# Reordering the last steps of an attention stage: projection before largest values, transposes and loads at other steps, unread products before the next stage

**Profile.** The page is one execution under the profiler, slowest core; times in us unless marked ns, Lnnn a source line. Parts: engine busy times, 40 slices in busy tenths (PEclk is TensorE's granted clock), DMA queues, the critical chain, the costliest instruction groups (busy, mean ns, idle before and its releaser), DMA issues. The chain is left out here.

```text
span 2300.8 us, 31167 instructions
## 1 busy us (share of the span) xinstructions
PE 2198.7 (96%) x12037; PEld 970.2 (42%) x12037; DVE 1692.0 (74%) x1696; ACT 1331.0 (58%) x1299; POOL 710.2 (31%) x655
## 2 busy tenths in 40 slices
PE   6998999999989899999999999999997899999999
PEld 3543333333323344444444444444443344444444
DVE  7757998998966676455433798888888787778773
ACT  3446666666644223223322887878786777777772
POOL 3645766675744211001100454444443000000000
PEclk9999999999999999999999999999999899999999
DMA  6454778787867677888775898778785465565552
GB/s 195 108 122 128 185 189 177 190 187 180 182 140 180 183 225 250 252 256 279 248 222 201 281 338 303 278 289 301 281 294 228 184 238 222 226 237 205 204 213 92
DMA packets 287190, 500.14 MB, mean 217 GB/s; under 512 B 187980, under 2 KB 190284, under 8 KB 250172
## 3 DMA queue, kind: packets, MB, share of 16 engines
q1 hardware_dynamic: 287036, 498.10, 68.8%
HBM read 247.75 MB, written 186.58 MB: 189 GB/s over the span
## 5 line engine op out<-in xcount | busy, mean ns | idle before, releaser
L1708 PE MATMUL banks<-XB,W 128*128 128x512 f16 x2304 | 500.3, 380 | 2.3 <-ACT XB L1734 2.3
L1708 PE MATMUL banks<-XB,WT 128*128 128x512 f16 x2304 | 497.4, 379 | 0.0
L2178 PE MATMUL banks<-W,OH 128*128 128x512 f16 x2256 | 488.9, 380 | 2.6 <-DVE OH L2284 2.6
L1728 ACT ACTIVATE OB<-banks,uns 128x512 f32<-128x512 f32 x384 | 255.8, 684 | 394.7 <-PE banks L1708 392.1
L1708 PEld LDWEIGHTS banks<-XB,W 128*128 128x128 f16 x2304 | 226.0, 98 | 276.2 <-issue 5.3
L1708 PEld LDWEIGHTS banks<-XB,WT 128*128 128x128 f16 x2304 | 225.4, 98 | 271.8
L2178 PEld LDWEIGHTS banks<-W,OH 128*128 128x128 f16 x2256 | 221.0, 98 | 270.3 <-DVE OH L2284 3.1
L2000 POOL TENSOR_TENSOR PR<-GS,OB 128x2048 f32<-128x2048 f32 x46 | 220.7, 4798 | 257.4 <-ACT OB L1728 247.5
L1817 DVE TENSOR_REDUCE amx<-OB 128x1 f32<-128x2048 f32 x48 | 109.7, 2285 | 239.9 <-ACT OB L1728 239.9
L762 PE MATMUL banks<-XC,AH 128*128 128x512 f16 x768 | 179.3, 385 | 5.2 <-POOL AH L1520 3.5
L703 PE MATMUL banks<-XD,WQ 128*128 128x512 f16 x768 | 177.0, 380 | 2.2 <-ACT QE L1008 0.8
(11 more groups left out here) (274 smaller groups left out, 2892.4 us busy)
## 6 DMA issues: line engine op xcount, KB each, us to landing
g_s<-OB SPq DMA_DIRECT2D x48, 1024.0 KB, 6.3
GL<-g_s SPq DMA_DIRECT2D x48, 1024.0 KB, 7.6
up_s<-OB SPq DMA_DIRECT2D x48, 1024.0 KB, 4.9
XA<-up_s SPq DMA_DIRECT2D x32, 1024.0 KB, 9.3
gq_s<-GQ SPq DMA_DIRECT2D x48, 512.0 KB, 4.7
XD<-gq_s SPq DMA_DIRECT2D x48, 512.0 KB, 6.7
XA<-in_x SPq DMA_DIRECT2D x16, 1024.0 KB, 6.3
QW<-QE SPq DMA_DIRECT2D x128, 128.0 KB, 3.1
```

Source lines behind the costliest of these rows:

```text
L1708: t = e.matmul(pk[:].rearrange("p (j t) -> p j t", j=4), WT[w][:, ot, wa, kk, :], XB[i % 2][:, xa, :, kk, :], start=(kk == 0 and wa == 0 a ...
L1728: e.activation(OB[n % 3][:, r, :], bank[(k + 4) % 8][:], ACT.Copy, scale=uns[:, 12 * w + ot:12 * w + ot + 1]).then_inc(s_ev, 1)
L2178: t = e.matmul(pk[:].rearrange("p (r n) -> p r n", r=4), OH[i % 2][:, a, ot, j * 128:(j + 1) * 128], WD[:, :, c, wa, o4, :], start=(ot == ...
```

**Timings so far.**

| what | value |
|---|---|
| time, median of 3 | 2302.61 us (2301.08 to 2303.28) |
| profiled execution | 2302.62 us, span 2300.8 us |
| TensorE busy over the span | 96% |
| TensorE busy, granted clock, 640 to 660 us | 18.38 of 20 us, 1.00 |
| 660 to 680 | 15.36, 0.83 |
| 680 to 700 | 15.75, 0.91 |
| 700 to 720 | 16.54, 0.91 |
| 720 to 740 | 19.38, 1.00 |
| 740 to 760 | 20.00, 1.00 |
| 760 to 780 | 12.55, 0.74 |
| 780 to 800 | 20.00, 1.00 |
| 12 products of an output projection, where nothing slows them | 2.76 us |
| wait of TensorE at L879, for the largest value over DVE | 4.78 us |
| gate products in a stretch of 20 us at granted clock 1.00 | 94 |
| reciprocal load RB: issued 642.67, GpSimd's use of it | 648.59 |
| last two reciprocal loads of batch 13 issued | 692.81 |

**Computes.**

```
B, S, D, heads, context, F = 16, 512, 512, 16, 120, 1536
x = x + xattn(layernorm(x), ctx, Wq, Wk, Wv, Wo)     # RoPE on q and k, softmax over 120 keys
h = layernorm(x)
h    = act_qdq(h)                      # 16 bits, scale = max|.| of the whole tensor / 32767
up   = act_qdq(h @ dq4(w_up).T)
gate = act_qdq(h @ dq4(w_gate).T)
sig  = fixed_qdq_u16(sigmoid(gate))
o    = act_qdq(act_qdq(gate * sig) * up)
x = x + o @ dq4(w_down).T
```

**Modification.** Four things change. (1) In steps from 64 on TensorE does the output projection before the largest scores, not after. (2) The gate tiles 0 to 10 are turned in steps 27, 31, ..., 63, 66 in place of steps 57 to 66 and one behind them. The wait on the scores that comes before each turn is fitted to the tile. (3) The loads of x1 for batches 0 and 1 are issued in step 66 in place of step 64. (4) TensorE runs 16 matmuls of 128x128 fp32 into bank 7 after its last projection, and 6 after the broadcast of the largest value; nothing reads them.

```diff
+GATE_TURN = (27, 31, 35, 39, 43, 47, 51, 55, 59, 63, 66)
...
         def sp_gate_turn(e, t):
 
-            e.wait_ge(s_c1, 48)
+            e.wait_ge(s_c1, 16 if t <= 2 else 32 if t <= 6 else 48)
             e.wait_ge(s_ws, 16 * (t + 1))
...
-                if s >= 57:
-                    sp_gate_turn(e, s - 57)
-
-                if s == 64:
+                if s in GATE_TURN:
+                    sp_gate_turn(e, GATE_TURN.index(s))
+
+                if s == NSTEP - 1:
                     for i in range(2):
...
                 if u == NU - 4:
-                    sp_gate_turn(e, NO - 2)
                     sp_gate_turn(e, NO - 1)
+
+        def pe_warm_id(e, i, n):
+
+            for k in range(n):
+                e.matmul(bank[i][:, 0:128], id32[:], id32[:], start=True, stop=True)
...
+                if s >= NU:
+                    for u in output_at(s):
+                        pe_output(e, u)
                 if 0 <= s - 2 < NU:
                     pe_largest(e, s - 2)
...
-                for u in output_at(s):
+                for u in output_at(s) if s < NU else []:
                     pe_output(e, u)
...
             e.wait_ge(s_dn, 7)
+            pe_warm_id(e, 7, 16)
             e.wait_ge(s_g, 1)
             e.transpose(PB[0:1, 6, 0:128], gm[:, 14:15], id32[:]).then_inc(s_at, 1)
             e.wait_ge(s_ar, 10)
             e.matmul(PB[:, 6, 128:129], ones[:], amr[0:1, 9:10], start=True, stop=True).then_inc(s_ab, 1)
+            pe_warm_id(e, 7, 6)
```

**Effect.** Run time stayed within half a per cent, down by 0.34%.

The changed kernel takes 2293.24 us (median of 10 runs, 2292.05 to 2300.15), the kernel before, run beside it, 2302.01 us (10 runs, 2297.63 to 2306.07). The ratio is 0.9966, with a 95% interval of 0.9954 to 0.9979: it is faster by a third of a per cent.

The account below looks back on a forecast made before the run. TensorE was taken to bound the kernel, with the change acting on its waits and lower clock at the end of attention. 8 + 5.5 + 1 + 1.5 - 1 - 1.5 = 13.5 us won gave 2289 us, range 2283 to 2298.

Parts of the forecast that it names:

- no gate tile is turned in steps 60 to 62 any more: Steps 61 and 62: TensorE's 5.79 us wait for the query eviction goes, with about 2 us of slow-clock matmuls; 8 us won.
- the price of the turns in their new places: Steps before the end of attention: nine tile transposes moved to earlier steps cost 1 us in all.
- The strongest way to a slower kernel: Earlier transposes delay query exchanges, nine times 2 us; x1 loads hold batch 14's reciprocals 4 us; near 2311 us; slower 0.05.
- The reciprocals of batch 13: End of attention: last loads take about 6 us, not 12, so low parts are ready some 5.5 us sooner.
- the later tiles help here too: Batch 13's reciprocals: later tiles, together with later x1 loads, shorten the last reciprocal loads to about 6 us from 12.
- The gain in clock: The 12 products behind the wait for batch 13 took 4.44 us against 2.76 at full clock; another 1 us or so won.
- the new order of projection and largest scores would be swallowed: End of attention: two 2.17 us waits go, but TensorE only reaches batch 13's data earlier; mostly swallowed.
- The x1 loads beside the sums of batch 14: End of attention: x1 loads, now issued later, stand beside the sums of batch 14; 1.5 us lost.
- The unread products: Gaps before the gate products: partly filled; of 2.9 us the first 125 gate products lost to the clock, 1.5 come back.

**Why the prediction was right in its direction and too large in its size.**

**The main cause of the measured gain is that no gate tile is turned in steps 60 to 62 any more.** There TensorE had waited 5.79 us for ScalarE to evict the queries and then ran at the lower clock. With the tiles alone put back to their old steps, the rest of the change kept, the kernel took 2298.99 us, 0.9996 of the kernel before, and the exchange of query halves took 10.6 us from issue to use in place of 3.1. With only three turns moved out of those steps and nothing else changed, it took 2294.46 us, 0.9974 of before, against 2293.24 us and 0.9966 for the whole change. The forecast was 8 us for this; steps 61 and 62 became 8.6 us shorter in the profiles, 26.76 to 18.13.

That exchanges, reciprocal loads and turns slow each other fits what the Trainium skill says (DMA: Bandwidth & Descriptors, "Queues, rings and completion order"): the transfers of one issuing engine share one ring on each of the DMA engines, where descriptors are consumed in ring order, while completions need not keep it. The trace agrees so far as it shows them all issued by SyncE, and the exchange as the one that came late.

**The step that failed is the price of the turns in their new places.** It was put at 1 us in all, for nine of them, without a row behind it. The profiles show 5.7 us: steps 27 to 60 took 321.28 us before and 326.99 after. Four turns stood in these steps before and nine do now. With nine they took 326.5 to 328.7 us in four kernels, with six (three of them moved to steps 27, 31 and 35) 321.9 and 323.0, with the four of the old places 320.3 and 321.3. The waits are spread thin: between 300 and 620 us GpSimd waited 7 us longer for exchanged halves than with the tiles put back, VectorE 5 and TensorE 6. That DMA contention on the exchanges is the path is read from these waits; no run took it away alone. The strongest way to a slower kernel had named this mechanism and given it 2 us a turn; counted over the nine it was there at about a third of that.

**The reciprocals of batch 13** were forecast to give 5.5 us and 1 more in clock. From step 63 to the second of the last four units it took 47.75 us before and 40.83 after, 6.9 less. The reason given was right in its main part: with the x1 loads alone put back ahead of the last reciprocal loads, these took 11.6 us from issue to use again, against 6.7, and TensorE waited 6.88 us in place of 3.27. That the later tiles help here too, as was forecast, did not show: with them put back alone the reciprocals took 7.2 us. The gain in clock was luck. TensorE's wait before the 12 products of batch 13 had hardly changed (3.46 us before, 3.27 after), yet they took 2.75 us in place of 4.44; with only the unread products left out, which come later, the wait was 3.43 us and the products took 5.28.

**That the new order of projection and largest scores would be swallowed** was right. With the old order put back the kernel took 2290.79 us, 0.9955 of before. The new order brings TensorE sooner to the low parts of batch 13, which come no sooner for it: the wait there is 3.27 us with it and 0.5 without.

**The x1 loads beside the sums of batch 14** were put at 1.5 us of loss. The stretch from the second of the last four units to the last block grew by 2.25 us, and the wait for a low part of batch 14 from 0.62 to 2.87 us. With the loads put back the sums of batch 14 returned in 4.2 us in place of 7.0 and that wait was gone. How much of it TensorE feels depends on when it comes: with only the unread products left out the sums took 6.8 us and the wait was 0.68, since slower products had brought TensorE there 2.95 us later.

**The unread products** were put at 1.5 us, half of what the first 125 gate products had lost by the clock (29.99 us is 3.0 more than 125 at 216 ns; given as 2.9). They keep the granted clock at 1.00 (2.4 GHz) where it was 0.56 and 0.76 without them. The Trainium skill calls the throttled state the default one, which activity releases (TensorE: Matmul & The Clock Gate, "What's actually happening"). The trace agrees for most waits: in the end of attention of all profiled kernels, 12 products of the projection right behind a wait of 2 us or more took 4.33 to 5.28 us eight times. But they took 2.75, the time that they take where no wait stands ahead, two times, both in the kernel after, behind waits of 3.27 and 2.87 us. What the unread products are worth is 1.2 us by the gate products and the gap ahead of them, and the kernel without them took 2291.76 us, so in the times it can't be seen. Of the 2.2 us by which the gate products of the profiled executions differ between before and after, 500.3 and 498.1, only 0.8 went away with them.

So the sum of 13.5 us was too large because of the price of the turns above all, a term 4.7 us too small; 10.5 us came in the profiled executions and 8.8 in the medians. Open is which of the turns of steps 60 and 61 held up the exchange, and when a wait of some 3 us brings the lower clock and when not. The second has its price: with six turns in place of nine in steps 27 to 60 and the others in steps 63 to 66 or behind them, the kernel won 4.0 us in steps 27 to 60 and still took 2294.18 us, and 4.2 us of what its end of attention lost were products at the lower clock behind waits of 3.21 and 3.57 us.

**What to carry to other kernels.**

A transfer that is in no hurry has a price wherever the steps are balanced to within a microsecond: look for the wait it causes now, and count what it will cost over all the new places: here five more turns in steps 27 to 60 cost 5.7 us, though no single wait of TensorE there was longer than 1.7 us. Move the ones that hit the wait, not all of them: here three moved turns brought most of what the whole change did. When an engine is brought sooner to a wait for data of another chain, ask first what brings the data sooner.

**What the runs showed of the hardware that was not expected.**

A query half of 128 KB, with two 256 KB loads of reciprocals issued behind it, took 10.6 and 10.8 us from issue to use in the two kernels with a DMA transpose ahead of it and another behind (with the tiles back, and before). Without these two transposes it took 3.1, 3.1, 4.0 and 4.8 us in the four kernels that also have none in steps 57 and 58, and 6.8 and 7.3 us in the two that have them there; what made this last difference is not known.

A wait of TensorE of about 3.4 us was followed by twelve products at 4.44 or 5.28 us in some kernels, and one of 3.27 us by twelve at 2.75 us, at no loss: nearly the same wait costs up to 2.5 us more or nothing.
